# Cross-attention blocks: the scores of a quad are issued one slot ahead, between the fourth transpose and the last quarter of the linear work

## The chip, the cores and the metric

One NeuronCore of a Trainium2 chip runs the whole program. Its engines are TensorE (PE; its weight loads are listed apart as PEld), VectorE (DVE), ScalarE (ACT), GpSimd (POOL) and SyncE (SP, which issues most DMAs). Each runs its own instructions in the order in which they were written, and they meet at semaphores. The metric is the device time of one execution in microseconds, lower being better.

## The reference

Two transformer layers run one after the other over x (4 batches, 512 rows, 512 columns, fp32), with 16 heads of 32 columns and a hidden width of 2048. Both read the same context tensor `ctx_2048` (4, 512, 512).

```python
# layer 0
ln_out = layernorm(hidden_states, ln1_s, ln1_b)
q, k, v = jnp.split(ln_out @ w_qkv + b_qkv, 3, axis=-1)
ctx = merge_heads(attention(split_heads(q), split_heads(k), split_heads(v), ltor_mask))
x = hidden_states + ctx @ w_ao + b_ao
ln_out = layernorm(x, ln2_s, ln2_b)
q = ln_out @ w_q + b_q
k, v = jnp.split(encoder_states @ w_kv + b_kv, 2, axis=-1)
x = x + merge_heads(attention(q, k, v, cross_mask)) @ w_co + b_co
ln_out = layernorm(x, ln3_s, ln3_b)
return x + gelu(ln_out @ w1 + b1) @ w2 + b2
# attention(q, k, v, mask)
scores = jnp.einsum('bhqd,bhkd->bhqk', q, k) / jnp.sqrt(jnp.float32(HD))
scores = scores * mask - 10000.0 * (1.0 - mask)
return jnp.einsum('bhqk,bhkd->bhqd', jax.nn.softmax(scores, axis=-1), v)
# layer 1: layer norm, cross-attention with a mask over the keys, residual, layer norm, gelu MLP, residual
```

## The kernel before

**Units.** The work is cut into 28 units: seven kinds times four batches. Units 0 to 3 are self-attention, 4 to 7 cross-attention, 8 to 15 the MLP of layer 0 in two halves, 16 to 19 the attention of layer 1 (kind "keys"), 20 to 27 its MLP. Units 0 to 7 and 16 to 19 are the two chains of attention (`CHAINS`); units 0 and 16 open a chain (`OPENS`), 7 and 19 end one (`ENDS`). Within a chain everything is one software pipeline, written out by hand for each engine.

**Slots.** An attention unit has 16 slots. Slot s belongs to a quad: the four heads of group s // 4 with the 128 query rows of s % 4, four "items" of 128x512 scores. What TensorE does in a slot, in the letters that the text uses:

- **S**, `scores` (L856): the scores of quad s, four matmuls of 32 contraction rows that share the array, into PSUM banks 0 to 3. It waits until the scores of the quad before have been read (`s_free`, or `rowmin_done` in a "keys" unit).
- **V**, `values` (L871): probabilities times values of quad s - 2, sixteen groups of matmuls of 32 output columns, into bank 6.
- **T0 to T3**, `item_turn` (L833): the four items of quad s - 1, each transposed in four 128x128 pieces into bank 4 or 5, alternating. Each waits for the item's exponential and for its bank.
- **M0 to M3**, `linear` (L730 to L732): a quarter each of the slot's linear work, mostly one job of 12 matmuls (3 per quarter): an eighth or so of the q, k, v or output projections that this or the next unit needs (`jobs_in`). All these jobs use bank 7, so M0 waits until the job of the slot before was taken out of it.
- **R**, `reciprocal_turn` (L841), in slots 0, 4, 8, 12: the transpose of the softmax reciprocals, also through bank 4 or 5.
- tile turns (L825): transposes of context tiles and of layer-norm tiles for the next unit, at the end of slots 6 to 9 ahead of a self-attention unit, 8 to 12 ahead of the other attention kinds, 10 to 13 ahead of an MLP (`tiles_in`).

A slot runs S, V, T0, M0, T1, M1, T2, M2, T3, M3, then R and tiles where there are any.

**The other engines.** DVE multiplies the four banks of scores by the mask in one instruction (`mask_scores`, L997, which frees the scores), then adds the additive mask and takes each row's minimum (L1019; in "keys" units L1013 does both in four instructions from PSUM). ACT runs, in slot s: the exponentials of items 2 and 3 of quad s - 1 (L1193), the eviction of the q, k or v job of slot s - 1 from bank 7 (`evict`, L1174, L1179), at some slots the context (L1211) or a weight's high part (L1219), then the copies of T0 and T1 (L1187), the exponential of item 0 of quad s, the copy of T2, the exponential of item 1, the copy of T3, and last the copy of R (L1203) or the staging of tiles (L1158, L1162). Output jobs ("o", slots 4 to 7) are taken out by DVE (`add_residual`, L987). POOL normalises the layer-norm tiles (L597), takes their high parts (L605), and prepares the low parts of weights (L587).

**The opening of a chain.** Two jobs, q and k of head group 0, run ahead of slot 0. Slots 0 and 1 hold two jobs each (the four of v), slots 2 and 3 q and k of group 1, slots 4 and 5 those of group 2, slots 6 and 7 none. `Plan` numbers all jobs and transposes and their banks in advance, in the order in which TensorE does them.

Of the kernel before, what the change touches and what calls it, by code (L numbers as in the profile page):

```python
# [8 lines left out]
KT = D // P  # L9
TT = S // P  # L10
G = P // HD
# [5 lines left out]
QUADS = NG * TT  # L17
# [41 lines left out]
def jobs_in(u, s):  # L59

    opens = u in OPENS
    if s < 4:
        if opens:
            return [[("v", u, 0), ("v", u, 1)], [("v", u, 2), ("v", u, 3)], [("q", u, 1)], [("k", u, 1)]][s]
        return [[("q", u, 1)], [("k", u, 1)], [("q", u, 2)], [("k", u, 2)]][s]
    if s < 8:
        if opens:
            return [[("q", u, 2)], [("k", u, 2)], [], []][s - 4]
        return [("o", u - 1, s - OUT_AT)]
    if s < 10:  # L70
        return [[("k", u, 3)], [("q", u, 3)]][s - 8]
    if u in ENDS:
        return []
    n = u + 1
    return [[("v", n, 0)], [("v", n, 1)], [("v", n, 2)], [("k", n, 0)], [("q", n, 0)], [("v", n, 3)]][s - 10]
# [42 lines left out]
class Plan:  # L118


    def __init__(self):
        self.t_no, self.a_no, self.d_no = {}, {}, {}
        self.x_no, self.ln_no = {}, {}
        self.bank_of, self.before = {}, {}
        on = [None] * 8

        def entry(key):
            self.t_no[key] = len(self.t_no)

        def tile(key):  # L130
            entry(key)
            self.x_no[key] = len(self.x_no)
            if key[0] == "l":
                self.ln_no[key] = len(self.ln_no)

        def job(key, bank):
            numbers = self.d_no if key[0] in "od" else self.a_no
            numbers[key] = len(numbers)
            self.before[key] = on[bank]
            self.bank_of[key] = bank  # L140
            on[bank] = key

        def ups(u, first, end, turn_at):
            for m in range(first, end):
                job(("u", u, m), m % 4)
                if u + 1 < UNITS and 0 <= m - turn_at < TT:
                    tile(("l", u + 1, m - turn_at))

        def downs(u):
            for t in range(TT):  # L150
                job(("d", u, t), 7 - t % 2)
                if u == 4 * B - 1 and t < 2:
                    tile(("e", u + 1, 2 * t))
                    tile(("e", u + 1, 2 * t + 1))

        for t in range(TT):
            tile(("l", 0, t))
        for chain in CHAINS:
            job(("q", chain[0], 0), 0)
            job(("k", chain[0], 0), 1)  # L160
            for u in chain:
                for s in range(QUADS):
                    quad = QUADS * body_of(u) + s
                    opening = u in OPENS and s == 0
                    if not opening:
                        entry(("p", G * (quad - 1)))
                        entry(("p", G * (quad - 1) + 1))
                    amid, ends = tiles_in(u, s)
                    if amid:
                        tile(amid)  # L170
                    if not opening:
                        entry(("p", G * (quad - 1) + 2))
                        entry(("p", G * (quad - 1) + 3))
                    if s % TT == 0 and not opening:
                        entry(("r", NG * body_of(u) + s // TT - 1))
                    for key in ends:
                        tile(key)
                    for i, key in enumerate(jobs_in(u, s)):
                        job(key, 7 - i)
            u = chain[-1]  # L180
            end = QUADS * (body_of(u) + 1)
            for g in range(G):
                entry(("p", G * (end - 1) + g))
            entry(("r", NG * (body_of(u) + 1) - 1))
            ups(u + 1, 0, 6, 4)
            for t in range(TT):
                job(("o", u, t), 7 - t % 2)
            ups(u + 1, 6, UP, 4)
            downs(u + 1)
            last = u + 2 * B  # L190
            for m in range(u + 2, last + 1):
                ups(m, 0, UP, TURN_AT)
                downs(m)

        self.piece_no, self.low_no = {}, {}
        on_dve = on_pool = 0
        for phase, order in enumerate(SLOT_ORDER):
            for slot in order:
                for kt in range(KT):
                    self.piece_no[phase, slot, kt] = len(self.piece_no)  # L200
                    if (phase, slot) in LOW_ON_DVE:
                        self.low_no[phase, slot, kt] = ("dve", on_dve)
                        on_dve += 1
                    else:
                        self.low_no[phase, slot, kt] = ("pool", on_pool)
                        on_pool += 1
        self.pieces = list(self.piece_no)
        self.bias_no = {}
        for phase in (0, 1, 2, 4, 5):
            for u in range(B * phase, B * phase + B):  # L210
                for t in range(TT):
                    self.bias_no[u, t] = len(self.bias_no)
        self.mask_no = {(0, t): t for t in range(TT)}
        for u in range(B, 2 * B):
            for t in range(TT):
                self.mask_no[u, t] = len(self.mask_no)
        for u in range(4 * B, 5 * B):
            self.mask_no[u, 0] = len(self.mask_no)
# [6 lines left out]
def xattn_program(nc, ins, out):  # L225
# [54 lines left out]
    with ctx:  # L280
# [445 lines left out]
        def _(pe):  # L726
# [161 lines left out]
            def attention_slot(u, s):  # L888
                quad = QUADS * body_of(u) + s
                opening = u in OPENS and s == 0  # L890
                amid, ends = tiles_in(u, s)
                scores(u, s)
                if not (u in OPENS and s < 2):
                    values(quad - 2)
                for g in range(G):
                    if not opening:
                        item_turn(G * (quad - 1) + g)
                    linear(u, s, g)
                    if g == 1 and amid:
                        tile_turn(amid)  # L900
                if s % TT == 0 and not opening:
                    reciprocal_turn(NG * body_of(u) + s // TT - 1)
                for tile in ends:
                    tile_turn(tile)
# [42 lines left out]
            for chain in CHAINS:  # L947
                for kt in range(KT):
                    qk_part(("q", chain[0], 0), kt)
                for kt in range(KT):  # L950
                    qk_part(("k", chain[0], 0), kt)
                for u in chain:
                    for s in range(QUADS):
                        attention_slot(u, s)
                turn_over(chain[-1])
                for u in range(chain[-1] + 1, chain[-1] + 1 + 2 * B):
                    mlp_unit(u)
# [195 lines left out]
        def _(act):  # L1153
# [141 lines left out]
            def mlp_unit(u):  # L1295
# [17 lines left out]
                if u == 4 * B - 1:  # L1313
                    n = u + 1
                    for piece in late[0:3]:
                        weight_high(piece)
                    stage(("e", n, 0))
                    stage(("e", n, 1))
                    for piece in late[3:6]:
                        weight_high(piece)  # L1320
                    stage(("e", n, 2))
                    stage(("e", n, 3))
                    for piece in late[6:]:
                        weight_high(piece)
                    weight_high((4, 2, 0))
                    weight_high((4, 2, 1))
                    evict(("q", n, 0))
                    weight_high((4, 2, 2))
                    weight_high((4, 2, 3))
                    evict(("k", n, 0))  # L1330
                else:
                    for piece in late:
                        weight_high(piece)
# [3 lines left out]
            def opening_high(i):  # L1337
                if 0 < i < len(opening_pieces) - RAW + 1:
                    fetch(act, opening_pieces[i + RAW - 1])
                weight_high(opening_pieces[i])  # L1340
# [17 lines left out]
            evict(("k", 0, 0))  # L1358
            opening_high(10)
            opening_high(11)  # L1360
            for chain in CHAINS:
                for u in chain:
                    for s in range(QUADS):
                        attention_slot(u, s)
                turn_over(chain[-1])
                for u in range(chain[-1] + 1, chain[-1] + 1 + 2 * B):
                    mlp_unit(u)
# [27 lines left out]
```

How the kernel before makes its waits and increments, by code:

```python
        def wait_job(engine, key):  # L412
            if key[0] in "od":
                engine.wait_ge(d_done, d_no[key] + 1)
            else:
                engine.wait_ge(a_done, a_no[key] + 1)
# [1 line left out]
        def wait_low(engine, piece):  # L418
            where, n = low_no[piece]
            engine.wait_ge(w_lo_done[where], n + 1)
# [13 lines left out]
            def load_tile(key):  # L434
                what, u, t = key
                n = x_no[key]
                if n >= XIN:
                    sp.wait_ge(x_lo, n - XIN + 1)
                if what == "e":
                    src = ctx_in
                else:
                    src = source[u // B]
                    if source_phase[u // B] is not None:
                        sp.wait_ge(stored[t], 16 * (B * source_phase[u // B] + u % B + 1))
                sp.dma_start(xin[:, n % XIN, :], dram_rows(src, u, t)).then_inc(x_loaded[n % XIN], 16)
# [1 line left out]
            def load_res(u, t):  # L447
                if u:
                    sp.wait_ge(stored[t], 16 * u)
                if added_phase[u // B] is not None:
                    sp.wait_ge(stored[t], 16 * (B * added_phase[u // B] + u % B + 1))
                sp.dma_start(res[:, t, :], dram_rows(added[u // B], u, t)).then_inc(res_loaded[t], 16)
# [1 line left out]
            def store(what, u, t):  # L454
                sp.wait_ge(d_free, d_no[what, u, t] + 1)
                sp.dma_start(dram_rows(result[u // B], u, t), res[:, t, :]).then_inc(stored[t], 16)
```

## Time and profile before

| | us |
|---|---|
| median of 3 runs | 2275.56 |
| lowest, highest | 2274.27, 2280.97 |
| the profiled execution's own time | 2281.1 |
| its span | 2279.3 |
| TensorE busy | 2143.1 (94%) |
| ACT busy | 1487.5 (65%) |
| DVE busy | 1308.3 (57%) |
| POOL busy | 764.7 (34%) |

The span is the time from the program's first to its last instruction in the profiled execution. Busy shares are over the whole span; matmuls are pipelined and their ends are modelled, so the starts are the firmer numbers.

### The profile page before, as it was taken

What the parts mean: (1) busy time and instruction counts of PE and PEld (TensorE: products, weight loads), DVE (VectorE), ACT (ScalarE), POOL (GpSimd) and SP (SyncE); (2) the same over time, 40 slices, a digit from 0 to 9 for tenths busy, and PEclk for the clock granted to TensorE, in tenths of its full rate; (3) what the DMA queues carried; (4) which work ended last, traced back from release to release, by engine and by line L of the source; (5) the groups of instructions that cost most, each with busy time, mean ns of one, the idle gap of its engine ahead of it and who ended that gap; (6) DMA issues with size and microseconds to landing.
All of it is one profiled execution on the core that took longest, in us unless ns stands there. A gap on an engine that the chain in (4) does not pass through costs nothing.

```text
span 2279.3 us, 44136 instructions
## 1 busy us (share of the span) xinstructions
PE 2143.1 (94%) x16897; PEld 1610.9 (71%) x16897; DVE 1308.3 (57%) x2449; ACT 1487.5 (65%) x3396; POOL 764.7 (34%) x713
## 2 busy tenths in 40 slices
PE   5899999989899999989999999999999979999999
PEld 3677676757676676657787877667676757887787
DVE  4878787887888888963333234454545453334331
ACT  4888888888788888872333235888888894234421
POOL 3412222161422314254555234140404154347320
PEclk9999999999999999989999999999999999999999
DMA  4001011021211111213124133010101031133211
GB/s 162 11 1 57 1 52 34 29 70 47 63 46 48 43 48 48 93 34 102 56 79 130 62 104 113 7 52 20 58 19 59 25 102 61 65 99 102 73 51 51
DMA packets 73720, 135.55 MB, mean 59 GB/s; under 512 B 8253, under 2 KB 8873, under 8 KB 73513
## 3 DMA queue, kind: packets, MB, share of 16 engines
q1 hardware_dynamic: 71784, 129.59, 17.4%
q10 hardware_dynamic: 1728, 3.15, 0.4%
q8 instruction: 137, 2.24, 0.4%
q14 instruction: 71, 0.57, 0.1%
HBM read 103.34 MB, written 29.36 MB: 58 GB/s over the span
## 4 chain that ended last, share of the span: by engine, by line
PE 73%; ACT 9%; POOL 7%; DVE 6%; issue 4%; DMA 0%; ACTq 0%; SPq 0%; POOLq 0%; DVEq 0%
PE psum L730 16%; PE psum L731 15%; PE psum L732 15%; PE psum L833 12%; PE psum L856 7%; PE psum L871 5%; POOL xin L597 4%; ACT probs L1193 3%; ACT xin L1162 2%; PE psum L825 2%; DVE probs L997 2%; POOL rstd L595 1%; DVE probs L1019 1%; ACT pT L1187 1%; PE psum L841 1%
## 5 line engine op out<-in xcount | busy, mean ns | idle before, releaser
L1187 ACT ACTIVATE pT<-psum 128x512 f32<-128x512 f32 x768 | 454.0, 594 | 184.5 <-PE psum L833 181.6
L1193 ACT ACTIVATE probs<-probs,rowmin 128x512 f32<-128x512 f32 x768 | 549.9, 720 | 32.5 <-DVE rowmin L1019 30.1
L833 PE MATMUL psum<-ident,probs 128*128 128x128 f32 x3072 | 470.7, 278 | 17.9 <-ACT pT L1187 13.7
L833 PEld LDWEIGHTS psum<-ident,probs 128*128 128x128 f32 x3072 | 365.3, 142 | 136.2 <-issue 62.4
L997 DVE SCALAR_TENSOR_TENSOR probs<-psum,mask 128x2048 f32<-128x2048 f32 x128 | 293.2, 2291 | 160.4 <-PE psum L856 160.2
L1019 DVE CUSTOM_DVE_ANT_0 probs<-probs,maskadd 128x512 f32<-128x512 f32 x512 | 377.5, 780 | 3.3
L1228 ACT ACTIVATE probs<-psum,vecs 128x512 f32<-128x512 f32 x128 | 88.2, 689 | 422.3 <-PE psum L732 422.3
L871 PEld LDWEIGHTS psum<-pT,v_sb 128*32 128x32 f32 x6144 | 160.2, 111 | 156.3 <-issue 93.1
L1046 DVE TENSOR_TENSOR hT_lo<-probs,hT_hi 128x512 fp32r<-128x512 f32 x128 | 99.5, 786 | 282.0 <-ACT hT_hi L1235 282.0
L597 POOL TENSOR_SCALAR xin<-xin,moments,rstd 128x512 f32<-128x512 f32 x108 | 247.8, 2294 | 11.8
L611 POOL COPY rspread<-rinv 128x512 f32<-128x512 f32 x48 | 39.9, 832 | 624.4 <-DVE rinv L1028 624.4
L1013 DVE CUSTOM_DVE_ANT_0 probs<-psum,maskadd 128x512 f32<-128x512 f32 x256 | 163.6, 684 | 125.4 <-PE psum L856 125.4
L856 PE MATMUL psum<-k,q 32*128 32x512 f32 x1536 | 223.4, 652 | 8.2 <-ACT k L1179 5.9
L987 DVE TENSOR_TENSOR res<-psum,res 128x512 f32<-128x512 f32 x112 | 76.9, 688 | 264.6 <-PE psum L732 264.2
L871 PE MATMUL psum<-pT,v_sb 128*32 128x128 f32 x6144 | 213.1, 280 | 8.3 <-ACT pT L1187 6.9
L730 PE MATMUL psum<-encT_hi,w_hi 128*128 128x512 f32 x448 | 194.4, 434 | 14.5 <-ACT v_sb L1174 6.2
L730 PE MATMUL psum<-w_hi,hT_hi 128*128 128x512 f32 x512 | 199.6, 390 | 0.0
L732 PE MATMUL psum<-w_hi,hT_lo 128*128 128x512 f32 x512 | 199.2, 389 | 0.0
L731 PE MATMUL psum<-w_lo,hT_hi 128*128 128x512 f32 x512 | 199.2, 389 | 0.0
L730 PE MATMUL psum<-yT_hi,w_hi 128*128 128x512 f32 x448 | 195.6, 437 | 3.1 <-ACT k L1179 2.4
L1162 ACT ACTIVATE xin<-psum,vecs 128x128 f32<-128x128 f32 x448 | 167.8, 459 | 21.1 <-PE psum L825 19.9
L587 POOL TENSOR_TENSOR w_lo<-w_raw,w_hi 128x512 fp32r<-128x512 f32 x84 | 116.5, 1403 | 181.2 <-ACT w_hi L1219 181.2
(78 smaller groups left out, 3718.7 us busy)
## 6 DMA issues: line engine op xcount, KB each, us to landing
resid<-res SPq DMA_DIRECT2D x96, 256.0 KB, 2.0
xin<-resid SPq DMA_DIRECT2D x96, 256.0 KB, 3.5
res<-resid SPq DMA_DIRECT2D x96, 256.0 KB, 4.1
xin<-in_ctx SPq DMA_DIRECT2D x32, 256.0 KB, 4.6
w_raw<-in_L_xattn_w SPq DMA_DIRECT2D x32, 256.0 KB, 3.7
xin<-in_x SPq DMA_DIRECT2D x16, 256.0 KB, 4.6
res<-in_x SPq DMA_DIRECT2D x16, 256.0 KB, 4.3
mask<-in_mask_Bx1xSxS_ff SPq DMA_DIRECT2D x16, 256.0 KB, 2.6
```

The source lines that it names most:

```text
L597: nc.gpsimd.tensor_scalar(xin[:, i, :], xin[:, i, :], moments[:, i, 0:1], rstd[:, i, 1:2], ALU.subtract, ALU.mult).then_inc(ln_norm, 1)
L730: mm(dst, lhs[0], rhs[0], start=first, stop=False)
L731: mm(dst, lhs[0], rhs[1], start=False, stop=False)
L732: return mm(dst, lhs[1], rhs[0], start=False, stop=last)
L833: end = nc.tensor.transpose(dst[:, kt * P:(kt + 1) * P], probs[:, n % PROBS, kt * P:(kt + 1) * P], ident[:, :])
L856: mm(bank(SCORE + g), q32[h, j, qt * P:(qt + 1) * P], k32[h, j, :], start=True, stop=True)\
L871: end = mm(psum[HD * g:HD * (g + 1), AV, qt * P:(qt + 1) * P], v_sb[:, body % 2, kt, c:c + HD], pT[:, g, kt, :], start=kt == 0, stop=kt == ...
L997: nc.vector.scalar_tensor_tensor(out=probs[:, half:half + G, :], in0=psum[:, SCORE:SCORE + G, :], scalar=-SCALE, in1=mask[:, s % TT, :].un ...
L1019: nc.vector.tensor_tensor_reduce(out=probs[:, n % PROBS, :], in0=probs[:, n % PROBS, :], in1=maskadd[:, s % TT, :], scale=1.0, scalar=3.0e ...
L1162: end = nc.scalar.activation(staged(key)[:, ft, :], src[:, ft, :], ACT.Identity, bias=vec(shift, ft), scale=vec(scale, ft))
L1187: nc.scalar.activation(pT[:, n % G, :, :].rearrange("p k q -> p (k q)"), psum[:, TRANS + e % 2, :], ACT.Copy)\
L1193: nc.scalar.activation(probs[:, n % PROBS, :], probs[:, n % PROBS, :], ACT.Exp, bias=rowmin[:, c:c + 1], scale=-1.0, accum_out=rowsum[:, c ...
```

## The change

TensorE issues S of the next slot inside this one, behind T3 and ahead of M3. For slot 0 of a chain S is issued ahead of the chain's first slot, and for slot 0 of a unit in slot 15 of the unit before. Since S of slot 4 would need q and k of group 1, and S of slot 0 of a chain stands before them, the opening changes too: q and k of group 1 move from slots 2 and 3 to ahead of S of slot 0 (in banks 7 and 6), and slots 2 and 3 of an opening keep no linear work. ACT evicts these two jobs ahead of slot 0. No instruction is added or removed, and no arithmetic changes.

```diff
@@ jobs_in
         if opens:
-            return [[("v", u, 0), ("v", u, 1)], [("v", u, 2), ("v", u, 3)], [("q", u, 1)], [("k", u, 1)]][s]
+            return [[("v", u, 0), ("v", u, 1)], [("v", u, 2), ("v", u, 3)], [], []][s]
@@ Plan
             job(("q", chain[0], 0), 0)
             job(("k", chain[0], 0), 1)
+            job(("q", chain[0], 1), 7)
+            job(("k", chain[0], 1), 6)
@@ TensorE, attention_slot
                 amid, ends = tiles_in(u, s)
-                scores(u, s)
                 if not (u in OPENS and s < 2):
                     values(quad - 2)
                 for g in range(G):
                     if not opening:
                         item_turn(G * (quad - 1) + g)
+                    if g == G - 1:
+                        if s + 1 < QUADS:
+                            scores(u, s + 1)
+                        elif u not in ENDS:
+                            scores(u + 1, 0)
                     linear(u, s, g)
@@ TensorE, ahead of a chain
-                for kt in range(KT):
-                    qk_part(("k", chain[0], 0), kt)
+                for key in (("k", chain[0], 0), ("q", chain[0], 1), ("k", chain[0], 1)):
+                    for kt in range(KT):
+                        qk_part(key, kt)
+                scores(chain[0], 0)
@@ ACT, ahead of chain 2 (in mlp_unit) and of chain 1
                     evict(("k", n, 0))
+                    evict(("q", n, 1))
+                    evict(("k", n, 1))
...
+            evict(("q", 0, 1))
+            evict(("k", 0, 1))
```

What this does to the order on TensorE is seen where slot 0 of unit 1 ends and slot 1 begins. The rows are T3 (L833), M3 (L730 to L732), R (L841), S (L856), V (L871), T0 (L833) and the first matmul of M0. In the kernel before they stand so:

```order
L833 MATMUL psum<-ident,probs 128x128 x4
L730 MATMUL psum<-yT_hi,w_hi 128x512
L731 MATMUL psum<-yT_lo,w_hi 128x512
L732 MATMUL psum<-yT_hi,w_lo 128x512
L841 MATMUL psum<-ident,rspread 128x128 x4
L856 MATMUL psum<-k,q 128x512 x4
L871 MATMUL psum<-pT,v_sb 32x128 x16
L833 MATMUL psum<-ident,probs 128x128 x4
L730 MATMUL psum<-yT_hi,w_hi 128x512
```

In the changed kernel, whose line numbers are two higher here, the same stretch of TensorE is this:

```order
L835 MATMUL psum<-ident,probs 128x128 x4
L858 MATMUL psum<-k,q 128x512 x4
L732 MATMUL psum<-yT_hi,w_hi 128x512
L733 MATMUL psum<-yT_lo,w_hi 128x512
L734 MATMUL psum<-yT_hi,w_lo 128x512
L843 MATMUL psum<-ident,rspread 128x128 x4
L873 MATMUL psum<-pT,v_sb 32x128 x16
L835 MATMUL psum<-ident,probs 128x128 x4
L732 MATMUL psum<-yT_hi,w_hi 128x512
```

S has moved up past R and M3, so between R and M0 only V and T0 are left, and S now has full-array matmuls on both sides.

On ACT, the stretch that answers to it (copy of T3, copy of R, two exponentials, eviction of q, copies of T0 and T1) reads so in the changed kernel:

```order
L1195 ACTIVATE pT<-psum 128x512
L1211 ACTIVATE ctx<-psum 128x512
L1201 ACTIVATE probs,rowsum<-probs,rowmin 128x512 x2
L1187 ACTIVATE q<-psum,vecs 128x512
L1195 ACTIVATE pT<-psum 128x512 x2
```

Before the change the rows are the same and in the same order, each line number lower by 8.

## Rows read from the trace of the kernel before

**Rows 1.** The page, engines and the group of the mask multiply: busy, mean ns, idle before.

```profile
PE 2143.1 (94%) x16897; PEld 1610.9 (71%) x16897; DVE 1308.3 (57%) x2449; ACT 1487.5 (65%) x3396; POOL 764.7 (34%) x713
...
L997 DVE SCALAR_TENSOR_TENSOR probs<-psum,mask 128x2048 f32<-128x2048 f32 x128 | 293.2, 2291 | 160.4 <-PE psum L856 160.2
```

**Rows 2.** Busy time by stretch: unit 1, self-attention (stretch, length, engines, granted clock, DMA).

```profile
160.27:276.29 116.02, 113.00 (x1122) 81.85 (x1121) 94.73 (x172) 96.80 (x230) 24.09 (x24) 1.00 0.09 29
```

**Rows 3.** The same view: one plain slot; slots 6, 7 and 2, 3 of unit 16.

```profile
269.52:276.29 6.77, 6.77 (x70) 4.87 (x69) 4.87 (x11) 5.59 (x15) 0.00 (x0) 1.00 0.01 2
...
1458.38:1468.16 9.78, 8.52 (x113) 5.64 (x113) 5.07 (x16) 8.74 (x23) 0.00 (x0) 1.00 0.01 2
...
1426.20:1442.56 16.36, 13.68 (x138) 9.74 (x137) 5.32 (x17) 13.89 (x34) 2.85 (x3) 1.00 0.00 1
```

**Rows 4.** TensorE in order of time (start, length): T3, M3, S, V, T0, M0.

```profile
275.06 0.60 PE L833 MATMUL psum<-ident,probs 128*128 128x128 f32 x4
275.41 0.47 PE L730 MATMUL psum<-w_hi,encT_hi 128*128 128x512 f32 x1
275.73 0.40 PE L731 MATMUL psum<-w_lo,encT_hi 128*128 128x512 f32 x1
275.96 0.40 PE L732 MATMUL psum<-w_hi,encT_lo 128*128 128x512 f32 x1
276.29 1.14 PE L856 MATMUL psum<-k,q 32*128 32x512 f32 x8
277.36 1.08 PE L871 MATMUL psum<-pT,v_sb 128*32 128x128 f32 x32
278.37 0.66 PE L833 MATMUL psum<-ident,probs 128*128 128x128 f32 x4
278.78 0.48 PE L730 MATMUL psum<-encT_hi,w_hi 128*128 128x512 f32 x1
```

**Rows 5.** TensorE behind the R of unit 1, slot 0.

```profile
166.94 0.60 PE L841 MATMUL psum<-ident,rspread 128*128 128x128 f32 x4
167.47 1.14 PE L856 MATMUL psum<-k,q 32*128 32x512 f32 x8
...
170.21 0.50 PE L730 MATMUL psum<-yT_hi,w_hi 128*128 128x512 f32 x1
```

**Rows 6.** TensorE in slot 0 of unit 16, where linear work follows S.

```profile
1410.94 1.14 PE L856 MATMUL psum<-k,q 32*128 32x512 f32 x8 [0.78 <-ACT k L1179]
1412.01 0.50 PE L730 MATMUL psum<-w_hi,encT_hi 128*128 128x512 f32 x1
1412.35 0.39 PE L731 MATMUL psum<-w_lo,encT_hi 128*128 128x512 f32 x1
```

**Rows 7.** ACT behind the same R; two exponentials are left out between.

```profile
167.58 0.60 ACT L1203 ACTIVATE ctx<-psum 128x512 f32<-128x512 f32 x1 [0.43 <-PE psum L841]
...
169.48 0.67 ACT L1179 ACTIVATE q<-psum,vecs 128x512 f32<-128x512 f32 x1
```

**Rows 8.** TensorE behind a layer-norm tile at the end of unit 1, slot 8.

```profile
224.73 0.63 PE L825 MATMUL psum<-ident,xin 128*128 128x128 f32 x4 [1.05 <-ACT pT L1187]
...
228.93 0.50 PE L730 MATMUL psum<-yT_hi,w_hi 128*128 128x512 f32 x1 [0.90 <-ACT k L1179]
```

**Rows 9.** The table of waits on TensorE: total us, times, longest.

```profile
PE psum L825 <- ACT pT L1187: 15.4, 14, 2.5
...
PE psum L730 <- POOL w_lo L587: 1.9, 1, 1.9
```

**Rows 10.** Two pauses on TensorE, and TensorE's busy time and granted clock behind them.

```profile
465.76 0.41 PE L825 MATMUL psum<-ident,xin 128*128 128x128 f32 x2 [1.97 <-ACT pT L1187]
...
603.40 0.63 PE L825 MATMUL psum<-ident,xin 128*128 128x128 f32 x4 [1.83 <-ACT pT L1187]
...
465.80:469.80 4.00, 4.00 (x51) 1.00 0.23 87
...
603.95:607.95 4.00, 4.00 (x44) 0.57 0.32 122
```

## The prediction

> **What bounds the kernel now.** I read the page first: TensorE is busy 94% of the span, ACT 65%, DVE 57% [rows 1]. A busy share is an average over stages, so I cut the trace into units of attention next: one of self-attention lasts 116.02 us, with TensorE busy in 113.00 of them [rows 2]. Then into slots, in the letters of the section on the kernel. A slot with nothing but S, V and four each of T and M lasts 6.77 us, and TensorE is idle in none of them [rows 3]. So most slots cost what TensorE takes to issue them; the others also hold a wait. The change has to be priced in both kinds.
>
> **The switch between shapes.** I take distances from the start of one piece to the start of the next, since ends of matmuls are modelled. Before, a slot's boundary reads T3 275.06, M3 275.41, S 276.29, V 277.36, T0 278.37 [rows 4]: 0.35 + 0.88 + 1.07 + 1.01 = 3.31 us from T3 to T0. In the change it reads T3, S, M3, V, T0. T to S is 0.53 (R at 166.94, S at 167.47 [rows 5]; R is four transposes like T3). S to M is seen in the opening of the second chain: 1410.94 to 1412.01, 1.07, and the next matmul follows after 0.34 [rows 6]; the one after that takes 0.23 [rows 4]. M to V is nowhere in the trace. Below it is bounded by the next ordinary matmul, 0.23, above by M to S, 276.29 - 275.96 = 0.33; V is a change of array shape as S is, so I take 0.33. That makes 0.53 + 1.07 + 0.34 + 0.23 + 0.33 + 1.01 = 3.51, **0.20 us more** (0.10 with the lower bound). With an R or a tile at the slot's end the same pieces occur and the difference is the same. It pays for one more change of shape: S stood next to V, the other narrow piece, and now stands between two full-array pieces. It falls on each slot that has linear work beside its scores: 192 slots, less 20 without linear work after the change (2, 3, 6 and 7 of both openings, 10 to 15 of units 7 and 19), less 4 in which S stood before linear work already: 168. 168 x 0.20 = **+33.6 us**, and nothing covers it, since TensorE itself sets the pace there.
> The Trainium skill, "TensorEngine Tiling (Array Packing)", section Key Properties, says that changing the tiling mode drains the engine, which speaks against this change. Its page "TensorE: Matmul & The Clock Gate", section "Step-by-step: what each phase is for", puts the pipe's drain at about 128 cycles, at 2.4 GHz an estimate of 0.05 us; by that the term would be 168 x 0.05 = 9 us, and the sum 25 us smaller. Rows 4 to 6 say 0.20, and I go by them.
>
> **The wait that S now covers.** This term is larger. Behind an R, ACT copies R at 167.58, takes two exponentials, and evicts the linear job at 169.48 until 170.15, with no idle time on the way [rows 7]. The eviction frees bank 7, which M0 of the next slot waits for. So M0 starts at 170.21, 3.27 us after R at 166.94 [rows 5]. TensorE fills that with R, S, V and T0: 0.53 + 1.07 + 1.01 + 0.41 = 3.02 (the last from 278.37 to 278.78 [rows 4]), and waits 0.25. In the change S stands ahead of M3 and so ahead of R, and only 0.53 + 1.01 + 0.41 = 1.95 us of work lie between R and M0, while ACT's chain still begins at R and is as long, since ACT's order there is unchanged. The wait becomes 1.32, **1.07 us more**. Behind a tile of layer norm the chain is longer: tile 224.73, M0 228.93, 4.20 us, of which 0.90 idle [rows 8]; it becomes 1.97. ACT cannot shorten either: it stood idle 0.43 us before R's copy [rows 7] and will only stand idle longer.
> It takes a slot that ended in an R or a tile and held a job that ACT evicts (DVE frees the bank of an o job). From the tables: slots 5, 9, 10, 13 of unit 0 and 1, 9, 10, 13 of units 1 and 2 (12); 1 and 9 to 13 of units 3 to 6, 17 and 18 (36); 5 and 9 to 13 of unit 16 (6); 1 and 9 of units 7 and 19 (4). 58 slots, 27 of the long kind (9 and 10 of units 0 to 2, 11 to 13 of units 3 to 6 and 16 to 18). 58 x 1.07 = **+62.1 us**. A slot that ends in M3 is spared: there the chain starts at T3, with S still between T3 and M0, and its 3.27 us fit into 3.31 + 0.41 = 3.72 before and 3.92 after.
> Behind a tile without an ACT job T2 waits instead, for the bank of T0, which ACT copies behind the tile and two exponentials (and once behind the context's copy): 0.53 + 1.01 + 0.41 + 0.78 + 0.35 + 0.78 (M0, T1, M1), some 3.9 us, against ACT's 4.20, in one of the two slots with another 0.7 for the context; S used to add 1.07. Slots 7 and 8 of units 1 and 2, at 0.6 each: **+2 us**.
>
> **What it gives.** Tile turns waited 15.4 us in 14 places for ACT's copy of an item [rows 9], as before 603.40 [rows 10]. S now lies between T3 and the tile, 1.27 us with its switch, and DVE, which idled 160.4 us in all before the mask multiply for want of scores [rows 1], starts that multiply earlier. I take all of it: **-15 us** (bound on the other side: 14 x 1.27 = 18, so nearly all can be had). The opening: slots 2 and 3 of the second chain last 16.36 us, two slots without linear work 9.78 [rows 3], so -6.6 for each chain. Against that, 24 matmuls at 0.23, 5.5 us, move ahead of S(0), where 0.78 us of waiting for k [rows 6] and in the first chain 1.9 us of waiting for v's weights [rows 9] go away: +4.7 and +2.8. Net -1.9 and -3.8, **-6 us**.
>
> **The clock.** TensorE stood idle 1.83 us before 603.40, and the granted clock in the next 4 us was 0.57, a mix of its levels of 2.4 and 1.2 GHz; 1.97 us before 465.76, and it stayed at 1.00 [rows 10]. The change makes 27 pauses of 1.97 us. A stretch at 0.57 costs 0.43 x 4 = 1.7 us at the most, and nothing where another wait swallows it. I take half of the pauses at the middle, 0.85: **+12 us**, between 0 and 46.
>
> **Sum.** 33.6 + 62.1 + 2 - 15 - 6 + 12 = +88.7 us. The profiled execution took 2281.1 us around a span of 2279.3, which makes 2369.8; the median of the runs shown is 2275.6, 5.5 below it, so there **2364**, slower by 3.9%.
>
> **Rivals.**
> (a) Each long pause is followed by a stretch at the lower clock: 46 in place of 12, 2398. For it: 603.40. Against: 465.76.
> (b) S is no cover: bank 7 comes free as early as TensorE arrives, and only the switch counts: 33.6 - 15 - 6 = +13, 2288. Against: R to M0 is 3.27 us of unbroken ACT work [rows 5, 7].
> (c) The clock never falls, and M to V stands at its lower bound (168 x 0.10 = 17): 17 + 62.1 + 2 - 21 = +60, 2336. For it: 465.76. Against: 603.40. The skill's estimate of the drain would end near here as well.
> (d) Faster. The chain to M0 really starts at DVE: exponentials wait for row minima, and with scores 1.3 us ahead ACT is ahead everywhere. Then the waits at M0 (31 of 0.25, 27 of 4.20 - 3.02 = 1.18: 40 us) go, and the 62.1 and 2 never come: 33.6 - 40 - 15 - 6 = -27, 2248. It decides where the exponentials behind R or a tile wait for DVE and not for that turn. For it: DVE's 160.4 us before the mask multiply [rows 1]. Against: the gapless chain [rows 7], which began 0.43 us late on TensorE's account.
>
> **Chances.** Forecast (2345 to 2385) 0.60, (a) 0.15, (c) 0.10, (b) 0.06, (d) 0.05, and 0.04 for a term missed altogether. The range takes in (a), (c) and the bounds of the unknown costs and leaves (b) and (d) out: 2318 to 2402. A measurement of this kernel tells about 0.3%, 7 us, from nothing. (b) lies just beyond that, and a part of it counts as no change. Faster 0.05, same 0.04, slower 0.91.
>
> **What would show it.** Plain slots at 6.97 us in place of 6.77; S to M 1.07 and M to V 0.33. M0 idle 1.3 us behind an R and 2.0 behind a tile, released by ACT's eviction, and ACT idle longer before the copy of R. No tile turn that waits for an item's copy. Slots 2 and 3 of the openings near 5 us each. More stretches below full clock. I am wrong if plain slots stay at 6.77, if slots behind an R stay near 7, or if the clock takes more than the waits do.

## The result and the profile after

The changed kernel takes 2376.49 us (median of 4 runs, 2375.49 to 2379.28) against 2278.26 us (2274.27 to 2281.44) for the kernel before on the same chip: a ratio of 1.0432, 95% interval 1.0418 to 1.0446, so 4.3% slower. The forecast was 2364. The spans of the two profiled executions, on which all readings below rest, are 2279.3 and 2375.6 us: +96.3 where the sum had +88.7.

The page of the changed kernel (answers to [rows 1]; the last row is the group of POOL's normalisation of layer-norm tiles, which took 2294 ns each before):

```profile
span 2375.6 us, 44136 instructions
...
PE 2184.5 (92%) x16897; PEld 1622.9 (68%) x16897; DVE 1302.6 (55%) x2449; ACT 1483.8 (62%) x3396; POOL 798.8 (34%) x713
...
L1005 DVE SCALAR_TENSOR_TENSOR probs<-psum,mask 128x2048 f32<-128x2048 f32 x128 | 292.5, 2285 | 155.0 <-PE psum L858 155.0
...
L599 POOL TENSOR_SCALAR xin<-xin,moments,rstd 128x512 f32<-128x512 f32 x108 | 275.5, 2551 | 11.8
```

The counts are those of before, and so is the work of DVE and ACT. TensorE is booked as busy 41.4 us longer; the other 55 us of the span are idle time on it. The table of waits on TensorE (total us, times, longest; answers to [rows 9]) names them:

```profile
PE psum L732 <- ACT v_sb L1182: 43.2, 24, 1.9
PE psum L827 <- POOL xin L599: 29.6, 25, 2.8
PE psum L732 <- ACT q L1187: 26.6, 22, 2.0
PE psum L835 <- ACT pT L1195: 23.0, 23, 2.3
PE psum L732 <- ACT k L1187: 16.0, 12, 2.0
...
PE psum L827 <- ACT pT L1195: 0.4, 1, 0.4
```

L732 is M, and M0 waits for ACT's eviction of q, k or v: 85.8 us in 24 + 22 + 12 = 58 places, 31 of about 1.1 us and 27 of 1.9 to 2.0. Before, the same three rows came to 25.0 us in 35 places (17.4, 4.3 and 3.3).

TensorE at a plain boundary, unit 2 slot 14 (start, length; answers to [rows 4] and [rows 6]): T3, S, the three matmuls of M3, V, T0.

```profile
402.60 0.60 PE L835 MATMUL psum<-ident,probs 128*128 128x128 f32 x4
403.13 1.14 PE L858 MATMUL psum<-k,q 32*128 32x512 f32 x8
404.20 0.50 PE L732 MATMUL psum<-yT_hi,w_hi 128*128 128x512 f32 x1
404.54 0.40 PE L733 MATMUL psum<-yT_lo,w_hi 128*128 128x512 f32 x1
404.78 0.40 PE L734 MATMUL psum<-yT_hi,w_lo 128*128 128x512 f32 x1
405.11 1.08 PE L873 MATMUL psum<-pT,v_sb 128*32 128x128 f32 x32
406.12 0.65 PE L835 MATMUL psum<-ident,probs 128*128 128x128 f32 x4
```

T3 to S is 0.53 us, S to M 1.07, the next two matmuls follow after 0.34 and 0.24, M to V is 0.33, V to T0 1.01. Both prices that the prediction had to take from elsewhere or to bound are there.

Behind the R of unit 1, slot 0, and behind the layer-norm tile of slot 8 (answers to [rows 5] and [rows 8]); the number in brackets is idle time:

```profile
172.04 0.60 PE L843 MATMUL psum<-ident,rspread 128*128 128x128 f32 x4
172.56 1.08 PE L873 MATMUL psum<-pT,v_sb 128*32 128x128 f32 x32
173.58 0.66 PE L835 MATMUL psum<-ident,probs 128*128 128x128 f32 x4
...
175.30 0.50 PE L732 MATMUL psum<-yT_hi,w_hi 128*128 128x512 f32 x1 [1.07 <-ACT q L1187]
...
232.62 0.60 PE L827 MATMUL psum<-ident,xin 128*128 128x128 f32 x4
...
236.85 0.50 PE L732 MATMUL psum<-yT_hi,w_hi 128*128 128x512 f32 x1 [2.02 <-ACT k L1187]
```

R to M0 is 3.26 us (3.27 before) and tile to M0 4.23 (4.20). The distance hasn't changed, only what lies in it. ACT behind the same R, which answers to [rows 7]:

```profile
172.67 0.60 ACT L1211 ACTIVATE ctx<-psum 128x512 f32<-128x512 f32 x1 [1.71 <-PE psum L843]
...
174.57 0.67 ACT L1187 ACTIVATE q<-psum,vecs 128x512 f32<-128x512 f32 x1
```

From the copy of R to the eviction it is 1.90 us, as before. ACT has idled 1.71 us ahead of the copy where it idled 0.43: it was ready earlier, but its order puts the copy, which waits for R, ahead of the eviction.

Slots by stretch (stretch, length, busy time of PE, PEld, DVE, ACT and POOL with counts, granted clock, DMA share, GB/s): the plain slot above, slots 1 and 9 of unit 1, slot 12 of units 17 and 18. The first answers to [rows 3].

```profile
399.14:406.12 6.98, 6.98 (x73) 4.90 (x69) 5.50 (x11) 5.96 (x14) 0.00 (x0) 1.00 0.01 2
173.58:181.88 8.30, 7.23 (x72) 4.91 (x68) 4.98 (x11) 7.30 (x19) 0.00 (x0) 1.00 0.01 2
234.17:243.87 9.70, 7.68 (x76) 5.42 (x73) 6.14 (x12) 6.99 (x18) 5.41 (x4) 1.00 0.01 2
1694.34:1704.34 10.00, 8.12 (x80) 5.85 (x76) 4.16 (x12) 7.28 (x19) 5.31 (x6) 1.00 0.09 26
1823.14:1834.75 11.61, 9.72 (x80) 7.10 (x77) 4.15 (x12) 7.40 (x19) 5.29 (x6) 0.85 0.01 2
```

A plain slot is 0.21 us longer. Slot 1 lasted 7.03 and is 1.27 longer, slot 9 lasted 8.37 and is 1.33 longer: 0.21 for the switch and the rest for the wait. The last two rows do the same work; the second has a stretch at the lower of TensorE's two levels (2.4 and 1.2 GHz) in it, which costs it 1.61 us.

One thing in the profile after was not forecast. The tile turns' wait for an item's copy is gone (15.4 to 0.4 us), but the same turns wait longer for POOL (24.6 to 29.6). Most of that lies in slot 13 of units 3 to 6. That slot turns one more layer-norm tile in its middle, behind M1, and there TensorE now waits 1.64 us in each of the four units; before, it waited 1.15 in unit 3 and not at all in units 4 to 6. Unit 5 after the change, first TensorE and then POOL and DVE:

```profile
793.10 0.66 PE L827 MATMUL psum<-ident,xin 128*128 128x128 f32 x4 [1.64 <-POOL xin L599]
...
789.35 3.69 POOL L599 TENSOR_SCALAR xin<-xin,moments,rstd 128x512 f32<-128x512 f32 x1
```

```profile
789.34 0.68 DVE L1027 CUSTOM_DVE_ANT_0 probs<-probs,maskadd 128x512 f32<-128x512 f32 x1
```

In the kernel before, the same normalisation of the same slot took 2.09 us, and the row minimum on DVE that began 0.30 us behind it was the one that was stretched:

```profile
745.90 2.09 POOL L597 TENSOR_SCALAR xin<-xin,moments,rstd 128x512 f32<-128x512 f32 x1
```

```profile
746.20 1.00 DVE L1019 CUSTOM_DVE_ANT_0 probs<-probs,maskadd 128x512 f32<-128x512 f32 x1
```

After the change DVE's row minimum begins 0.01 us ahead of POOL's instruction and runs at its short length, and POOL's is the long one. The Trainium skill, "SBUF — State Buffer", section "Who interferes with whom", says that a DVE instruction with two SBUF inputs contends with a GpSimd instruction that reads SBUF. By that, a DVE order shifted by the earlier scores can move the loss from DVE to POOL; the trace shows both outcomes. No run here took the row minima away from POOL, so this cause is read, not shown by an experiment.

### The profile page after: what moved, and what is told of

The parts are those of the page before. It is cut to its first block, busy times and chain, and to the rows that moved or that the text cites. A ratio compares the mean times of both kernels' runs of the same rounds, so it can differ in the third digit from the quotient of the medians.

```text
span 2375.6 us, 44136 instructions
## 1 busy us (share of the span) xinstructions
PE 2184.5 (92%) x16897; PEld 1622.9 (68%) x16897; DVE 1302.6 (55%) x2449; ACT 1483.8 (62%) x3396; POOL 798.8 (34%) x713
## 4 chain that ended last, share of the span: by engine, by line
PE 74%; ACT 11%; POOL 7%; issue 4%; DVE 4%; DMA 0%; ACTq 0%; SPq 0%; POOLq 0%; DVEq 0%
PE psum L732 17%; PE psum L733 15%; PE psum L734 15%; PE psum L835 12%; PE psum L858 8%; POOL xin L599 5%; PE psum L873 5%; ACT probs L1201 4%; ACT xin L1170 2%; PE psum L827 2%; POOL rstd L597 1%; ACT pT L1195 1%; PE psum L843 1%; DVE probs L1005 1%; DVE probs L1027 1%
## 5 line engine op out<-in xcount | busy, mean ns | idle before, releaser
L835 PE MATMUL psum<-ident,probs 128*128 128x128 f32 x3072 | 476.5, 280 | 27.7 <-ACT pT L1195 23.0
L599 POOL TENSOR_SCALAR xin<-xin,moments,rstd 128x512 f32<-128x512 f32 x108 | 275.5, 2551 | 11.8
L732 PE MATMUL psum<-encT_hi,w_hi 128*128 128x512 f32 x448 | 195.1, 435 | 35.4 <-ACT v_sb L1182 14.5
L873 PE MATMUL psum<-pT,v_sb 128*32 128x128 f32 x6144 | 209.6, 277 | 11.6 <-ACT pT L1195 10.2
L732 PE MATMUL psum<-yT_hi,w_hi 128*128 128x512 f32 x448 | 196.0, 437 | 16.5 <-ACT k L1187 11.9
L732 PE MATMUL psum<-w_hi,hT_hi 128*128 128x512 f32 x512 | 199.5, 390 | 0.0
```

Of the source, the lines that this page charges most:

```text
L599: nc.gpsimd.tensor_scalar(xin[:, i, :], xin[:, i, :], moments[:, i, 0:1], rstd[:, i, 1:2], ALU.subtract, ALU.mult).then_inc(ln_norm, 1)
L732: mm(dst, lhs[0], rhs[0], start=first, stop=False)
L835: end = nc.tensor.transpose(dst[:, kt * P:(kt + 1) * P], probs[:, n % PROBS, kt * P:(kt + 1) * P], ident[:, :])
L873: end = mm(psum[HD * g:HD * (g + 1), AV, qt * P:(qt + 1) * P], v_sb[:, body % 2, kt, c:c + HD], pT[:, g, kt, :], start=kt == 0, stop=kt == ...
```

## The experiments

Two pairs of questions were put to the chip. Where does the loss arise: in S's neighbours, or in what lies between R and M0? And is it ACT's order that turns the missing cover into a wait? Each ratio is against the kernel before on the same chip.

**1. Only the plain slots.** S stands behind T3 only where the slot ends in M3; elsewhere it keeps its old place, behind R and tiles. The opening is the changed one.

```diff
-                    if g == G - 1:
+                    if g == G - 1 and not (ends or s % TT == 0 and not opening):
                         if s + 1 < QUADS:
                             scores(u, s + 1)
...
+                if ends or s % TT == 0 and not opening:
+                    if s + 1 < QUADS:
+                        scores(u, s + 1)
...
```

> The changed kernel, but S of the next slot goes behind T3 only in slots that end in M3; in slots that end in R or a tile it stays behind them, at its old place. The opening is the changed one. My theory (S was cover for ACT's chain from R or a tile to M0): only the change of shape is left, 96 slots at 0.20 us, +19, less about 7 for the opening, so about 2290 us, and M0 waits as long as before. Rival (early scores slow the slots in which they stand for another reason, by DVE and GpSimd meeting): it stays above 2310. Rival (early scores help DVE): below 2272.

Measured: 2291.51 us, ratio 1.0042 (1.0026 to 1.0058), span 2290.4. A plain slot, slot 9 of unit 1, and the largest of the eviction waits:

```profile
381.02:387.99 6.97, 6.97 (x72) 4.89 (x69) 5.49 (x11) 5.96 (x14) 0.00 (x0) 1.00 0.00 0
225.55:233.92 8.37, 7.47 (x76) 5.38 (x72) 6.28 (x12) 6.94 (x18) 3.46 (x5) 1.00 0.01 2
```

```profile
PE psum L732 <- ACT v_sb L1187: 17.1, 20, 1.1
```

The plain slot has the added 0.20, while slot 9 is back at the 8.37 us of before and the wait for v at the 17.1 us in 20 places of before (17.4, 20). The two effects are separate, and the larger part, some 85 us of the 98, belongs to the slots that end in an R or a tile. It is not all wait: their own 72 switches are 15 us of it, and the waits at M0 63 (85.8 us in the changed kernel, 22.9 here).

**2. S behind M3, ahead of R and tiles.** In a plain slot that is the old order; in the others S loses its place as cover.

```diff
-                    if g == G - 1:
-                        if s + 1 < QUADS:
-                            scores(u, s + 1)
...
                     linear(u, s, g)
...
+                if s + 1 < QUADS:
+                    scores(u, s + 1)
...
                 if s % TT == 0 and not opening:
```

> The changed kernel, but S stands behind M3 and ahead of R and tiles in every slot, next to V where nothing stands between. Cover theory: plain slots return to 6.77 us (110 slots, -22 against the changed kernel), while behind R or a tile M0 still waits 1.07 us more in 58 slots; about 2350 us, between 2340 and 2360. Rival (the change of shape amid full-array work is the main cost): it falls to within 15 us of the kernel before, under 2295.

Measured: 2360.95 us, ratio 1.0346 (1.0324 to 1.0368), span 2354.4; the median is 1 us above the expected range. A plain slot, slot 1 of unit 1, and its M0:

```profile
395.97:402.74 6.77, 6.77 (x73) 4.87 (x69) 5.49 (x11) 6.16 (x15) 0.00 (x0) 1.00 0.00 0
171.05:179.16 8.11, 7.04 (x73) 4.90 (x69) 4.85 (x11) 7.11 (x19) 0.00 (x0) 1.00 0.01 2
```

```profile
172.78 0.50 PE L732 MATMUL psum<-yT_hi,w_hi 128*128 128x512 f32 x1 [1.07 <-ACT q L1186]
```

The plain slot is at 6.77 again, so the 0.21 belongs to S standing between T3 and M3; the wait of 1.07 stays, although M3 now stands ahead of S. What counts is that S is ahead of R. There are 96 plain slots with linear work (the recorded 110 is a miscount), and 96 x 0.21 = 20 us agrees with the 21.2 by which the span is shorter than that of the changed kernel.

**3. The changed kernel with an earlier eviction.** ACT takes the job of such a slot out of bank 7 at that slot's end, ahead of the copy of R or the staging of the tiles, and not in the next slot behind two exponentials.

```diff
+def turns_last(u, s):
+    return bool(tiles_in(u, s)[1]) or s % TT == 0 and not (u in OPENS and s == 0)
...
-                    for key in jobs_in(u, s - 1) if s else jobs_in(u - 1, QUADS - 1):
-                        if key[0] != "o":
-                            evict(key)
+                    if s and not turns_last(u, s - 1) or s == 0:
+                        for key in jobs_in(u, s - 1) if s else jobs_in(u - 1, QUADS - 1):
+                            if key[0] != "o":
+                                evict(key)
...
+                if turns_last(u, s):
+                    for key in jobs_in(u, s):
+                        if key[0] != "o":
+                            evict(key)
                 if s % TT == 0 and not opening:
                     copy_reciprocals(base + s // TT - 1)
```

> The changed kernel, and ACT evicts the linear job of a slot that ends in R or a tile ahead of the copy of R or the staging, in place of behind two exponentials of the next slot. Cover theory: the chain to M0 is cut, the 62 us and the 40 us of waits that stood there before go, with some 14 us of lower clock, less some 8 us for T2's bank; 2376 falls to about 2270, and no M0 waits 1 us for ACT. Rival (ACT as a whole is too full in these slots, whatever its order): the wait moves to T2 and it stays above 2340.

Measured: 2306.33 us, ratio 1.0109 (1.0093 to 1.0125), span 2306.1: 69.5 us of span are won back, and the expectation of some 2270 is missed by 36. The waits at M0 are gone from the top of the table, and others have grown:

```profile
PE psum L832 <- POOL xin L604: 45.2, 28, 4.5
PE psum L840 <- ACT pT L1200: 35.8, 45, 2.3
```

```profile
752.88 1.12 PE L832 MATMUL psum<-ident,xin 128*128 128x128 f32 x4 [3.84 <-POOL xin L604]
```

Tile turns wait 45.2 us for POOL (29.6 in the changed kernel) and transposes 35.8 us for the copies of items (23.0). So the wait at M0 was ACT's order, as supposed, but part of it had covered the next limits: TensorE reaches the tile sooner, and POOL has not normalised it yet. The 14 us of lower clock that were expected back did not come either: the mean granted clock is 0.988, against 0.989 in the changed kernel, with the lower level now at long pauses of tile turns. The four transposes in the last row, at 1.12 us in place of some 0.6, stand in such a stretch.

**4. The kernel before with the same earlier eviction.**

> The kernel before, with ACT's eviction moved in the same way and nothing else. Cover theory: the 40 us of waits at M0 behind R and tiles go, 2278 falls to about 2240. Rival (S and V cover the chain already, or the waits move to the next transpose): 2265 to 2280.

Measured: 2260.75 us, ratio 0.9912 (0.9893 to 0.9932), span 2257.2, half of the expected gain. ACT behind the R of unit 1, slot 0, and the waits that have grown:

```profile
162.50 0.69 ACT L1184 ACTIVATE q<-psum,vecs 128x512 f32<-128x512 f32 x1
163.09 0.59 ACT L1208 ACTIVATE ctx<-psum 128x512 f32<-128x512 f32 x1
```

```profile
PE psum L830 <- POOL xin L602: 32.9, 30, 2.4
PE psum L830 <- ACT pT L1192: 17.7, 17, 3.0
PE psum L838 <- ACT pT L1192: 17.6, 21, 2.0
...
PE psum L846 <- POOL rspread L616: 4.7, 4, 1.4
```

The eviction now runs ahead of the copy of R. Against before, the first three rows are 8.3, 2.3 and 3.9 us larger, and R's wait for POOL's spread of the reciprocals, the last row, 4.1 (0.6 before): 18.6 of the missing 20.

**5. The opening alone.** The kernel before with q and k of group 1 ahead of slot 0, as in the change, and S at its old place.

```diff
-            return [[("v", u, 0), ("v", u, 1)], [("v", u, 2), ("v", u, 3)], [("q", u, 1)], [("k", u, 1)]][s]
+            return [[("v", u, 0), ("v", u, 1)], [("v", u, 2), ("v", u, 3)], [], []][s]
...
+            job(("q", chain[0], 1), 7)
+            job(("k", chain[0], 1), 6)
...
```

> The kernel before with the changed opening alone: q and k of group 1 ahead of slot 0, slots 2 and 3 of an opening without linear work, S at its old place. The trace of the change puts slots 2 and 3 of the two chains at -11.0 us together, and the start of the chains 1.2 and about 4.6 us later. Theory: -6 us, ratio 0.9965 to 0.998. Rival (the two jobs only move their time): 0.999 to 1.001.

Measured: 2276.47 us (median of 9 runs) against 2281.66, ratio 0.9976 (0.9966 to 0.9985): 5.2 us faster.

**6. Opening and earlier eviction.** Experiments 4 and 5 in one kernel.

> The kernel before with the changed opening and with ACT's early eviction (as in d). If the two are independent, -20 and -6: ratio about 0.989. If the opening's gain was a wait that the eviction also removes, 0.991.

Measured: 2257.39 us, ratio 0.9891 (0.9877 to 0.9904). The product of the two ratios is 0.9888, so the two gains add, as far as the intervals can tell.

**7. And POOL one step earlier.** Experiment 6, and POOL normalises the layer-norm tile of a slot's middle at the end of the slot before.

```diff
-                for tile in [amid] + ends:
-                    if tile and tile[0] == "l":
+                for tile in ends:
+                    if tile[0] == "l":
                         normalise_tile(tile)
...
+                if s + 1 < QUADS and tiles_in(u, s + 1)[0]:
+                    normalise_tile(tiles_in(u, s + 1)[0])
```

> As f, and GpSimd normalises the tile that is turned in the middle of slot 13 at the end of slot 12, ahead of the wait for the staging of the tile before it. In d the wait at that tile turn was 0.89 us in units 3 to 6 and 1.23 in 16 to 18. Theory: these seven waits go, 7 to 10 us below f, ratio about 0.985. Rival (GpSimd's pass only meets DVE elsewhere and slows row minima): equal to f.

Measured: 2249.77 us, ratio 0.9858 (0.9842 to 0.9873), span 2247.1. This is the fastest of all the kernels, 1.4% ahead of before. The tile turns' wait for POOL is down to:

```profile
PE psum L834 <- POOL xin L604: 26.2, 26, 2.1
```

from 32.3 us in 31 places in experiment 6.

**8. The same two edits on the changed kernel.** Only the place of S tells it from experiment 7, and ACT's late eviction is in neither.

> The changed kernel with the early eviction (as in c) and the early normalisation (as in h). It differs from h in the place of S alone. In c, slot 13 waited 3.84 us in unit 5 and 2.29 in 8 and 10th attention unit at that tile. Theory: with the chains cut S covers nothing, and the change costs its change of shape, 34 us over h less a few us of tile turns that S covers: 25 to 35 us over h. Rival (early scores pay once waits on other engines are gone): within 15 us of h.

Measured: 2289.35 us, ratio 1.0032 (1.002 to 1.0043), span 2284.7, a little more than expected. A plain slot, two waits, and the S of a "keys" unit:

```profile
381.02:388.00 6.98, 6.98 (x73) 4.90 (x69) 5.51 (x11) 6.00 (x14) 0.00 (x0) 1.00 0.00 0
```

```profile
PE psum L842 <- ACT pT L1202: 35.8, 48, 2.3
...
PE psum L865 <- DVE rowmin L1028: 8.0, 9, 2.3
...
PE psum L834 <- ACT pT L1202: 1.6, 6, 0.4
```

```profile
1744.38 1.14 PE L865 MATMUL psum<-k,q 32*128 32x512 f32 x8 [1.15 <-DVE rowmin L1028]
```

It is 39.6 us slower than experiment 7. The switch is 168 x 0.21 = 35.3 of it, and S waiting for row minima 5.7 more (8.0 us in 9 places, 2.3 in one in experiment 7). The other two rows cancel: the tile turns no longer wait for an item's copy (17.6 to 1.6 us), but the transposes do (18.9 to 35.8). These terms are 41 us; the tile turns' wait for POOL is 1.4 us smaller (26.2 and 24.8). With ACT's order mended, S ahead of M3 still costs 1.8% and on balance gives nothing back.

## Why the prediction came out as it did

**The switch** (+33.6). It measured 0.21 us a slot, x 168 = 35.3. M to V is at the upper bound of 0.33. Experiments 1 and 2 switch it on and off in plain slots, and experiment 8 shows it nearly alone. The Trainium skill, "TensorEngine Tiling (Array Packing)", section Key Properties, has a change of tiling mode drain the engine; the trace agrees that it costs, and 0.21 us for one more change, not the 0.05 estimated from the drain of the pipe, is its size here. Rival (c) leaned on the lower figure and fell.

**The wait that S covered** (+62.1). The table of waits has grown by 85.8 - 25.0 = 60.8 us, in exactly the 58 places counted. M0 idles 1.07 behind an R, not 1.3, because a row's idle time leaves out the 0.25 us that the sum of starts counts, before and after alike; the added time is the 1.07 that was priced. Rival (b), no cover, is refuted by this, and rival (d) too: ACT stood idle 1.71 us ahead of R's copy, and M0 came no sooner. Experiments 3 and 4 show the cause from the other side: with the eviction ahead of the copy these waits fall from 85.8 us to nothing in the table of the changed kernel, and from 25.0 to 2.2 in that of the kernel before.

**T2 and its like** (+2): the step that was mis-sized. The forecast looked at slots 7 and 8 of two units. The transposes' wait for ACT's copies grew from 13.7 us in 15 places to 23.0 in 23, so +9.3. Of it 1.5 us, in 4 places, lie in the openings' slots 2 and 3, which have little work between the transposes now, and are counted again in the gain of the opening.

**The tile turns** (-15). Their wait for the items fell by exactly 15.0. The step that failed is that all of it could be had: 5.0 came back as waits for POOL, which the prediction did not name, mostly at slot 13 of units 3 to 6. Net -10.

**The opening** (-6). From V of slot 2 to V of slot 4 the two chains took 15.86 and 15.68 us before and 10.88 and 10.48 after, so slots 2 and 3 gave 10.2 us where 13.2 were priced. V of slot 2 comes 1.4 us later in the first chain (58.43 and 59.85) and 4.9 later in the second, counted from the last V of the first chain (405.48 and 410.37 us). Net -3.9 in place; alone, in experiment 5, the opening gave -5.2 in the median.

**The clock** (+12). Of the 27 long pauses 10 were followed by a stretch at the lower level, each at some 1.6 us: fewer than the half that was assumed, and each dearer than the middle of the range. That is 16 us; but some stretches of before no longer occur. Within the span, low-clock stretches went from 37.5 us in 10 places to 54.6 in 15 (mean granted clock 0.992 and 0.989). At half speed the 17.1 us more cost 8.5. Five of the 15 have nothing to do with the long pauses at M0: they lie at the ends of the two chains, 3.4 us in the first and 17.1 in the second, where before it was 20.5 and 3.4. Rival (a), every pause, is refuted.

**The sum**: 35.3 + 60.8 + 9.3 - 10 - 3.9 + 8.5 = 100.0 us against 96.3. It is some 4 us too large; 1.5 of them are the waits in the openings that it holds twice, and the rest is not accounted for. The forecast had the sign, the two large terms and their places; it was 8 us low in the span because T2 and POOL were underrated by 7 and 5 and the opening's gain overrated by 2, partly offset by 3 too much for the clock. The median rose a little more than the span, by 98.2 us.

**What stays open**: why 10 of 27 like pauses were followed by the lower clock and 17 were not (in units 3 to 6 and 16 to 18, which have three of them each, 4 of the 7 first ones were, 5 of the 7 second ones, and none of the third); and whether POOL's long normalisation can be moved back by shifting DVE's row minima, which was not tried.

## What to carry to other kernels

Before an instruction group is moved earlier, look at what it was covering where it stood: here 1 us of scores lay over an ACT chain that starts only at R or a tile, and its loss was 61 of 96 us. Price the neighbours too: a narrow-tile matmul group set between full-array ones cost 0.21 us each time where it stood next to its like for nothing. And read the chain that the cover hid for its order: moving one eviction ahead of one copy removed those waits in either kernel, and only then did the next limit, POOL's tile, show in full.

## What the runs showed of the hardware

- Starts from one matmul to the next by shape, all at full clock: T3 to S 0.53 us (four pieces), S (eight pieces) to M 1.07, M to V 0.33 where M to an ordinary matmul is 0.24.
- In the changed kernel the granted clock fell within 1.5 us behind the end of pauses of 1.9 to 2.0 us in 10 of 27 places and stayed at 1.00 behind the others. A slot with such a stretch read 0.85 and lasted 11.61 us against 10.00.
- The same POOL tensor_scalar on 128x512 took 2.09 us when it began 0.30 us ahead of a row minimum on DVE, which took 1.00, and 3.69 us when it began 0.01 us behind one, which took 0.68. The group's mean on POOL rose from 2294 to 2551 ns, 27.7 us over 108, by a change that touched neither engine's program.
